# Loading the stacked query and key pieces of an attention head with six wide transfers instead of sixteen narrow ones

## The edit

The sixteen loads of 16 rows each per head and half become six loads of 48, 48 and 32 rows, for q and for k. The three copies of a q piece come from a source with a step of 0; the three k pieces come from a source that steps over the pieces. The rows of `stacks` get the same data. In the first stage the seven loads of head 0 are issued one behind each of seven stores, instead of three behind each.

```diff
-        Q_PIECES, K_PIECES = (0, 0, 0, 1, 1, 1, 2, 2), (0, 1, 2, 0, 1, 2, 0, 1)
-        HEAD_LOADS = 1 + len(Q_PIECES) + len(K_PIECES)
+        HEAD_LOADS = 7
 
         def load_part(sp, h, b, m):
+            t0 = b * N
             if m == 0:
                 src = factor_rows[bass.ds(h, 1), 0:N]
                 src = bass.AP(tensor=src.tensor, offset=src.offset, ap=[[1, P], [1, N]])
                 sp.dma_start(factors[:, b, :], src).then_inc(loaded[b], 16)
+            elif m <= 3:
+                first, s, copies = ((0, 0, 3), (3, 1, 3), (6, 2, 2))[m - 1]
+                src = q_split[s, bass.ds(h * HD, HD), t0:t0 + N]
+                src = bass.AP(tensor=src.tensor, offset=src.offset, ap=[[0, copies], *src.ap])
+                sp.dma_start(stacks[first * HD:(first + copies) * HD, b, 0, :], src).then_inc(loaded[b], 16)
             else:
-                which, c = divmod(m - 1, len(Q_PIECES))
-                rows = (q_split, k_split)[which][(Q_PIECES, K_PIECES)[which][c], bass.ds(h * HD, HD), b * N:(b + 1) * N]
-                sp.dma_start(stacks[c * HD:(c + 1) * HD, b, which, :], rows).then_inc(loaded[b], 16)
+                first, count = ((0, 3), (3, 3), (6, 2))[m - 4]
+                src = k_split[0:count, bass.ds(h * HD, HD), t0:t0 + N]
+                sp.dma_start(stacks[first * HD:(first + count) * HD, b, 1, :], src).then_inc(loaded[b], 16)
...
                     part = u - 4 * (NG // B) - SPLITS
-                    for m in range(HEAD_LOADS):
-                        if m // 3 == part:
-                            load_part(sp, 0, 0, m)
+                    if 0 <= part < HEAD_LOADS:
+                        load_part(sp, 0, 0, part)
...
-    LOADS = o["HEAD_LOADS"] * 16
+    LOADS = 7 * 16
```

## What the kernel has to compute

```python
h = _layernorm(x) * (1 + ca) + sa
q, k, val = proj(Wq), proj(Wk), proj(Wv)               # (b, 16 heads, 2048, 16)
scores = relu(einsum('bhqd,bhkd->bhqk', q, k)) * R_hat[None]   # R_hat: a factor by distance and head
scores = where(causal, -inf, scores)
attn = softmax(scores / sqrt(hd))
x = x + ga * (einsum('bhqk,bhkd->bhqd', attn, val) @ Wo + bo)
h = _layernorm(x) * (1 + cb) + sb
x = x + gb * ffn(h)      # top-k per expert, layer norm, fc1, gelu, fc2, scatter-add
```

## The kernel as it stood

| what | value |
|---|---|
| median of 3 runs | 1543.13 us (1541.89 to 1543.84) |
| the profiled execution: its time, its span | 1541.89 us, 1539.7 us |
| granted PE clock, mean | 0.967 |
| PE busy | 1431.2 us (93%) |
| VectorE (DVE) busy | 1200.4 us (78%) |
| ScalarE (ACT) busy | 1063.9 us (69%) |
| GpSimd (POOL) busy | 927.6 us (60%) |
| DMA queue q1, share of 16 engines | 27.5% |

### Profiler output for the unedited kernel

One profiled execution on the slowest core, in us unless ns is written; L12 is line 12 of the kernel. 1 busy time (PEld: TensorE's weight loads), 2 busy tenths in 40 slices (PEclk: granted clock), 3 DMA queues, 4 the chain that ended last, 5 costly groups with the idle time before them and its releaser, 6 DMA issues. The chain is left out here.

```text
span 1539.7 us, 43968 instructions
## 1 busy us (share of the span) xinstructions
PE 1431.2 (93%) x16185; PEld 1134.2 (74%) x16342; DVE 1200.4 (78%) x3701; ACT 1063.9 (69%) x2294; POOL 927.6 (60%) x1542
## 2 busy tenths in 40 slices
PE   6897999999999999999999999999997647999997
PEld 4553888888888888888888888888876546676675
DVE  6746999999999999999999999999975796223222
ACT  3455888888888889888888889888874761211211
POOL 3335777788778877788777877778783003234322
PEclk9997999999999999999999999999998857999999
DMA  6354233222322233223322233222335324334431
GB/s 224 103 176 133 62 85 91 62 63 75 89 76 62 62 87 91 62 63 100 94 73 62 66 85 90 62 63 76 113 131 154 99 90 152 86 90 126 128 78 22
DMA packets 97720, 142.59 MB, mean 93 GB/s; under 512 B 25712, under 2 KB 77312, under 8 KB 93408
## 3 DMA queue, kind: packets, MB, share of 16 engines
q1 hardware_dynamic: 89738, 128.73, 27.5%
q0 software_dynamic: 6464, 9.29, 3.2%
q10 hardware_dynamic: 1302, 1.74, 0.3%
HBM read 109.56 MB, written 30.15 MB: 91 GB/s over the span
## 5 line engine op out<-in xcount | busy, mean ns | idle before, releaser
L813 PE MATMUL score_ps<-region_s 128*128 128x384 bf16 (+3 forms) x1123 | 355.4, 349 | 13.2 <-DVE maxima L892 4.5
L824 PE MATMUL turn_ps<-ident,region_x 128*128 128x128 f32 x2048 | 330.2, 274 | 6.6 <-issue 4.9
L824 PE MATMUL turn_ps<-ident,region_a 128*128 128x128 f32 x2048 | 328.7, 274 | 4.4
L927 POOL TENSOR_SCALAR region_x<-region_x,maxima 128x1664 f32<-128x1664 f32 (+3 forms) x128 | 202.1, 1579 | 177.1 <-ACT region_x L864 173.7
L824 PEld LDWEIGHTS turn_ps<-ident,region_a 128*128 128x128 f32 x2048 | 255.2, 141 | 41.6 <-ACT region_c L859 10.1
L892 DVE CUSTOM_DVE_ANT_0 region_x<-score_ps,region_t,maxima 128x512 f32<-128x512 f32 (+1 forms) x416 | 269.0, 699 | 16.6 <-remote 16.6
L824 PEld LDWEIGHTS turn_ps<-ident,region_x 128*128 128x128 f32 x2048 | 253.1, 141 | 27.8 <-ACT region_o L859 6.5
L859 ACT ACTIVATE region_p<-turn_ps 128x512 f32<-128x512 f32 x384 | 224.0, 608 | 67.8 <-PE turn_ps L824 67.7
L859 ACT ACTIVATE region_o<-turn_ps 128x512 f32<-128x512 f32 x448 | 265.8, 616 | 0.2
L864 ACT ACTIVATE region_x<-region_x 128x384 f32<-128x384 f32 (+1 forms) x512 | 247.2, 507 | 3.9 <-DVE maxima L892 3.4
L892 DVE CUSTOM_DVE_ANT_0 region_a<-score_ps,region_t,maxima 128x512 f32<-128x512 f32 (+1 forms) x352 | 230.5, 694 | 17.3 <-remote 17.3
(11 more groups left out here) (220 smaller groups left out, 2349.1 us busy)
## 6 DMA issues: line engine op xcount, KB each, us to landing
region_t<-factor_rows SPq DMA_DIRECT2D x32, 1024.0 KB, 5.8
region_s<-q_split SPq DMA_DIRECT2D x256, 64.0 KB, 2.3
region_s<-k_split SPq DMA_DIRECT2D x256, 64.0 KB, 2.3
region_x<-in_fc_t SPq DMA_DIRECT2D x16, 1024.0 KB, 8.6
q_split<-region_o SPq DMA_DIRECT2D x16, 384.0 KB, 2.7
k_split<-region_t SPq DMA_DIRECT2D x16, 384.0 KB, 2.6
heads_out<-region_o SPq DMA_DIRECT2D x254, 17.0 KB
region_x<-in_x SPq DMA_DIRECT2D x4, 1024.0 KB, 15.5
```

What stands on the lines that cost most here:

```text
L813: nc.tensor.matmul(score_ps[:, j % SB, 0:(hi - lo) * P], stacks[:, b, 0, t * P:(t + 1) * P], stacks[:, b, 1, lo * P:hi * P], start=True, s ...
L824: last = nc.tensor.transpose(turn_ps[:, (h * NR + j) % TB, q * P:(q + 1) * P], rows[t][:, k * P:(k + 1) * P], ident[:, :])
L927: nc.gpsimd.tensor_scalar(row, row, maxima[:, 4, n:n + 1], 1.0, ALU.add, ALU.mult).then_inc(shifted_pool, 1)
```

## On the chip

Slower: a run takes 0.64% more time than it did.

The changed kernel took 1553.53 us (median of 6 runs, 1549.59 to 1556.34) against 1543.49 us for the kernel before (6 runs, 1539.37 to 1547.43): ratio 1.0064, 95% interval 1.0048 to 1.0081. It is slower by about 10 us, where no change was forecast. The profiled execution of it took 1549.07 us, with a span of 1547.2 us against 1539.7 us; the two traces can therefore show 7.5 us of the 10.

A forecast was written before the change was run, and what follows sets the result against it. It took the tensor engine to bound attention (busy 31.43 of 32.00 us), with issue savings off the path and at most 0.5 us back in the first stage: 1543.1 - 0.3 = 1542.8 us, range 1540.6 to 1545.0.

The forecast's parts named there:

- That the wide loads change nothing but the issue time: SyncE's queue, per head and half: 17 loads become 7, same bytes; issue falls from 8.1 to 3.2 us.
- That up to 0.5 us comes back near the end of the first stage: End of first stage: ScalarE waits 1.9 + 0.9 us for stores; tensor engine fully busy, so at most 0.5 us returns.
- That some 23 us of slack cover a late load in attention: Attention: a half's rows are wanted only when the other half's scores end, leaving some 23 us of slack.
- The way to slower that was named: Attention: late wide load or burst makes each half's scores wait 0.3 us, 31 times, 9 us, 1552 us; slower 0.06.

## Review

### Why the prediction was wrong

The change made the kernel slower by 0.64%, some 10 us, where 0.3 us faster was forecast. The main cause: the wide loads have the copies, or the pieces, as the outermost step of their source (size 3 or 2), and such a load was moved by 3 or 2 of the 16 DMA engines, as its packets show. The stores behind it in the same queue, on which the end of the first stage hangs, waited for those engines. With nothing changed but the order of the steps, the 16 rows outermost and the copies inside, the six wide loads took 1543.35 us, ratio to the kernel before 1.0011 (0.9995 to 1.0026), instead of the changed kernel's 1.0064 (1.0048 to 1.0081). With the wide loads for the first half of the first head alone, those between the stores of the first stage, the ratio was 1.0048 (1.0034 to 1.0061), so three quarters of the loss is made there, by six loads.

**Two independent readings give the number of engines.** The packets of 4 bytes fell by 7680, which is what 3 or 2 for each wide load give, and by 5120 with the rows outermost, which is 16 for each load. And once the wide loads of a set have only small stores of head results beside them, the DMA share is near 3 of 16 (0.19), then falls toward 2 of 16 (0.13) and below, two of the six loads being those on 2 engines. Windows of the changed kernel (last three numbers: clock, DMA share, GB/s), where the set (the loads for one half of a head) went out at 197.95 us:

```profile
203.00:208.00 5.00, 5.00 (x75) 3.91 (x74) 4.46 (x15) 4.72 (x13) 1.71 (x5) 1.00 0.82 226
208.00:213.00 5.00, 4.91 (x76) 4.06 (x75) 5.00 (x13) 5.00 (x13) 4.27 (x5) 1.00 0.23 79
213.00:218.00 5.00, 5.00 (x72) 4.22 (x71) 4.91 (x19) 4.52 (x11) 3.22 (x5) 1.00 0.17 68
218.00:223.00 5.00, 5.00 (x77) 4.13 (x75) 4.42 (x13) 4.48 (x11) 4.72 (x8) 1.00 0.11 38
```

In the kernel before, where the same set went out at 191.40 us, the queue is quiet 15 us later; the small stores alone make a share of 0.03:

```profile
201.40:206.40 5.00, 4.91 (x76) 4.06 (x75) 5.00 (x13) 5.00 (x13) 4.27 (x5) 1.00 0.57 184
206.40:211.40 5.00, 4.89 (x71) 4.22 (x72) 4.90 (x19) 4.51 (x11) 3.18 (x5) 1.00 0.03 8
```

68 GB/s at a share of 0.17 is 68 / (0.17 x 16) = 25 GB/s for each busy engine; the windows before and after it give 21 and 22. The DMA page of the Trainium skill (DMA: Bandwidth & Descriptors, section "Why a DMA increments its semaphore by 16 and not by 1") states the rule: take the slowest dimension whose size is not 1 on each of the two sides; the number of engines is the largest one up to 16 that divides both sizes. For sources of 3 x 16 x 2048 and 2 x 16 x 2048 into 48 and 32 partitions that gives 3 and 2, for 16 x 3 x 2048 it gives 16; the packet counts of these runs agree.

**That the wide loads change nothing but the issue time: this step failed.** The issue was put at 0.45 us a load, 3.2 us a set; it took 0.7 us a wide load, 1.12 us for the unchanged load of the factors, and 5.3 us a set. That error is harmless, as the issue lies off the path. What was left out is the transfer: the bytes were counted as unchanged, and their spread over the engines, 3 or 2 instead of 16, was put at nothing without a reason. The stores behind them took 6.8 and 6.1 us to land instead of 2.9 and 3.4 us.

**That up to 0.5 us comes back near the end of the first stage: the wrong sign.** The prediction took the tensor engine (PE) to be the limit there, being busy 25.00 of 25.00 us up to 115 us. ScalarE's 2.8 us of waits for stores were read as something that could only shrink. They were a sign that the stores were close to the path: four buffers hold the split pieces, and ScalarE refills one only when its store, four units back, has landed. A wide load puts 16 rows of 4 KB, 64 KB, on each of its engines, and a store adds 384 / 16 = 24 KB: 88 KB at the 21 to 25 GB/s of the windows above make an estimate of 3.6 to 4.3 us for a store and its load. ScalarE's waits for stores grew from 2.8 us to 13.9 us, and its timeline in the changed kernel shows a pace of 3.5 us, just under that estimate (start, duration, instruction, and in brackets the idle time ahead of it and what ended it):

```profile
119.56 0.59 ACT L346 CAST region_o<-psum_proj 128x512 bf16<-128x512 f32 x1 [1.39 <-DMA q_split<-region_o]
...
123.09 0.59 ACT L346 CAST region_o<-psum_proj 128x512 bf16<-128x512 f32 x1 [2.42 <-DMA q_split<-region_o]
...
126.60 0.59 ACT L346 CAST region_t<-psum_proj 128x512 bf16<-128x512 f32 x1 [2.40 <-DMA k_split<-region_t]
...
130.11 0.59 ACT L346 CAST region_t<-psum_proj 128x512 bf16<-128x512 f32 x1 [2.41 <-DMA k_split<-region_t]
```

The same four units stood 1.7 to 1.9 us apart in the kernel before, the last 6.5 us earlier:

```profile
123.59 0.58 ACT L343 CAST region_t<-psum_proj 128x512 bf16<-128x512 f32 x1 [0.79 <-DMA k_split<-region_t]
```

PE did not set the end: its last work of the stage begins at 122.75 us and takes 3.62 us, about as in the kernel before (123.21 us), and then it waits 10.83 us for attention, where it waited 3.83 us. Before, and then after the change:

```profile
117.63 5.74 PE L534 MATMUL psum_proj<-region_a,region_s 128*128 128x512 f32 x13
123.21 3.62 PE L543 MATMUL psum_val<-region_s,region_a 128*128 128x256 f32 x16
130.66 0.80 PE L813 MATMUL score_ps<-region_s 128*128 128x384 bf16 x2 [3.83 <-DVEq L877]
```

```profile
120.93 1.98 PE L537 MATMUL psum_proj<-region_a,region_s 128*128 128x512 f32 x4 [0.31 <-DVE region_c L431]
122.75 3.62 PE L546 MATMUL psum_val<-region_s,region_a 128*128 128x256 f32 x16
137.19 2.92 PE L816 MATMUL score_ps<-region_s 128*128 128x384 bf16 x7 [10.83 <-DVEq L880]
```

The stage ends when the last pieces are split and stored, which comes after PE's last matmul in both kernels. PE has three projection buffers and can run ahead of the splitting: after the change its last projection ends at 122.91 us and ScalarE begins to split it at 130.11 us, where the two were 123.37 and 123.59 us before. So PE stays busy while the splitting falls behind, and the 6.5 us of lag at ScalarE go in full into the start of attention (136.71 against 130.18 us for the first set behind the stage). Single traces of this stage differ by some 2 us: with the wide loads in the first stage alone that set went out at 137.25 us, and in the three runs that had no load on few engines there at 128.48, 128.94 and 130.36 us.

**That some 23 us of slack cover a late load in attention: right for the loads.** The changed kernel's set keeps its engines busy for some 20 us after its issue, and still the period of the halves is 31.44 us in both kernels. What the step missed is a transfer other than the set. Behind one set in the ninth head's stretch four large loads of head results follow. Their issue took 2.56 us before and 9.23 us after the change; the stores of the sums of the softmax and the load that gathers them, queued behind it, came late, and VectorE, which had not waited there, waited 2.0 us for the gather:

```profile
708.04 9.23 SPq L126 DMA_DIRECT2D region_c<-heads_out  x4
...
737.30 0.34 SPq L132 DMA_DIRECT2D compact<-heads_out  x1
737.69 2.21 SPq L183 DMA_DIRECT2D region_s<-q_split  x3
```

With the wide loads in the attention stage alone the ratio was 1.0018 (1.0006 to 1.0029), some 2.8 us. Across this spot the starts of the next three sets of the changed kernel advance by 36.19, 29.57 and 30.10 us, 95.86 in all, where three halves of 31.44 us make 94.32: 1.5 us. From its first to its last set the whole attention stage of that kernel took 1.7 us longer than before. What makes up the rest of the 2.8 us is open.

**The way to slower that was named had the right object and the wrong place.** It had a wide load hold up other transfers and priced it at 0.3 us for each of 31 halves, 9 us. That the total, some 10 us, came out near it is chance: the traces show 6.5 us once, in the first stage, and 1.5 us once, in attention, and the other 2 us are not located. Moving the loads between the stores cost nothing: narrow loads in the new places took 1544.05 us, ratio 0.9999 (0.9985 to 1.0013).

### What to carry to other kernels

Before merging transfers, look at the outermost size of the source and of the destination, not only at the bytes: with copies or pieces outermost (3, 2) a load shrank from 16 engines to 3 or 2, and putting the 16 rows outermost restored them at no cost, since the order of the stacked rows is free when q and k share it. A short wait for a DMA ahead of an engine (here up to 0.9 us at a time) can be the sign of a ring of buffers near its limit; price what happens if those transfers take twice as long before calling the stretch bound by another engine. Fewer and wider issues gain nothing where the issuing queue is off the path: with all 16 engines kept, ten loads fewer in each of 32 sets gave a ratio of 1.0011 (0.9995 to 1.0026).

### What the runs showed of the hardware that was not expected

A transfer that uses few engines delays later ones of the same queue that use all 16: unchanged stores of 384 KB landed in 6.8 and 6.1 us instead of 2.9 and 3.4 us, with the DMA share from 115 to 130 us down from 0.62 to 0.44. It also reached the issuing queue: the issue of four loads of 256 KB went from 2.56 us to 9.23 us, and to 12.35 us with the wide loads in the attention stage alone, and the load of the factors behind a set took 1.12 us instead of 0.42 us to issue, as if the queue had to wait for room behind the busy engines; that reason is argued, not shown. A wide load on 3 engines took 0.7 us to issue, and with the rows outermost three of them took 1.83 us, 0.6 us each, against 0.45 us for a narrow one of 16 rows. It is not the number of rows alone, for the load of the factors has 128 and took 0.42 us in the kernel before; what sets the issue time is open.
